# A two-hop graph attention layer on eight cores: finals by tiles, an earlier class wait, and five class tiles on ScalarE in packed chunks

## The chip, the cores and the metric

One Trainium2 chip; the kernel runs on eight of its cores at once, with no traffic between them. The metric is the device time of the slowest core in microseconds (us). Each core has TensorE (PE: matmuls; PEld: its weight loads), VectorE (DVE), ScalarE (ACT), GpSimd (POOL) and SyncE (SP, which here issues every DMA). Engines run apart from each other and meet at semaphores.

## What is computed

A layer norm with ReLU, then an attention layer over a given 0/1 adjacency matrix of 8192 x 8192, used twice (two hops):

```python
h = jnp.maximum(_layernorm(x, axis=-1), 0.0)          # x: 8192 x 256, becomes x below
...
feat_1 = x @ a[:Fdim]
feat_2 = x @ a[Fdim:]
e = jax.nn.leaky_relu(feat_1 + feat_2.T, ALPHA)
att = jnp.where(adj > 0, e, NEG_INF)
U = jax.nn.softmax(att, axis=1)
prop_u = U @ x                                        # first hop
rowsum = jnp.sum(U * P, axis=1)                       # P = 0.5 * U
...                                                   # feat: from x, prop_u, rowsum, soft threshold
pu = U @ feat                                         # second hop
feat_odd2 = feat - coe[3] * pu
feat_even2 = pu + feat_odd2 * rowsum[:, None]
feat_odd2 = coe[0] * feat_odd2 + (1.0 - coe[0]) * h0
out = coe[1] * feat_even2 + (1.0 - coe[1]) * feat_odd2
```

The layer's output is added to the input x of the layer norm.

## The kernel before

**Division.** Four cores share one half of the rows (4096 "own" rows), and each of the four has 64 of the 256 feature columns. A core needs feat for all 8192 rows in the second hop, so it does the first hop for all rows, and the second for its own 4096.

**Masks.** Leaky ReLU has two branches. For a pair of nodes the sign of feat_1 + feat_2 decides which branch holds, its *class*. With the class known, exp(e) splits into a row factor and a column factor, so each hop is two matmuls on 0/1 masks: mask 1 is "edge, class positive", mask 2 is "edge, class negative". TensorE loads a 128 x 128 block of a mask as weights and streams 132 (first hop) or 128 (second hop) columns of values.

**Chunks.** The adjacency arrives in 128 chunks of 2 MB (two halves of 1 MB each), in the order in which they are used, into a ring of six half slots. Chunks 0 to 63 are the other half's rows, in four blocks of 1024 rows (chunk = 4 column tiles, 128 x 1024 each); chunks 64 to 127 are the own rows, in eight blocks r = 0 to 7 of 512 rows (chunk = 8 column tiles, 128 x 512 each). Below, "place g" is a chunk's number (0 to 7) within its own-row block: chunk c = 64 + 8r + g.

**One chunk c, by engine.**
- ScalarE: `class_edge(c)` makes some class tiles (`act_share(c)`: 1 of 4, or 3 of 8), L541; `edge_half(2c)`, `edge_half(2c+1)` turn the two halves of f32 adjacency to bytes, L549. Its order is: edges of c, class tiles of c+1, edges of c+1, and so on. At the end of a block it also takes the sums out of PSUM (`take_sums`, L609/L610, and `take_unit`, L625).
- VectorE: `mask1(c)` (L785), the first compare of c+1 (L772), `mask2(c)` (L791), the other compares of c+1, and in some chunks `pack(c)` (L850, L853, L856), which packs the two masks to one bit each for the second hop at the end.
- TensorE: first hop of chunk c (L1028, L1030), then, for own rows, second-hop matmuls whose column values are known already (L1002, L1004).
- SyncE: issues the loads of the ring; half i waits until the half that held its slot has been turned to bytes (`edge_done`). Halves 16 to 19 find unused slots; half 20 is the first that waits for a slot of the steady ring, that of half 14, the first half of chunk 7.

ScalarE's edges of chunk c wait until `mask2(c-2)` is done, because there are two edge buffers. Its class tiles for c wait for the same event, though the class buffer of that parity is free once `mask1(c-2)` is done: mask 2 does not read it.

**Packed chunks.** The second hop needs feat of all own rows; where it isn't known yet when a chunk passes, the masks are packed (`PACKS`, 20 chunks): 64, 66, 68, 70 in block 0; 73, 75, 77, 79; 81, 83, 85; 91, 93, 95; 99, 101; 109, 111; 117; 127.

**The end.** After the last chunk VectorE unpacks batch after batch (`unpack`, L875, L877), TensorE does the 36 missing second-hop steps from them, ScalarE takes each finished unit (512 rows, 4 tiles of 128 x 64) out of PSUM, and VectorE makes its final (`combine` with part 1: L396, L405, L406, L407, L410): add the low parts, two products with row factors, their sum, and the sum with the rows that GpSimd prepared. Each of these five waits for the one before. Finals of units 0 to 2 stand between unpacks, those of 3 to 7 behind the last one. ScalarE may take a unit only when the unit before has been added (`added_done`), since the low parts have one buffer. SyncE stores each unit. Part 0 of `combine` runs on GpSimd inside the chunk loop.

Nothing is scheduled by a planner: each engine runs its own list, in the order in which the code is written.

Of the kernel before, what the change touches and what calls it, by code (L numbers as in the profile page):

```python
# [24 lines left out]
ALU = mybir.AluOpType  # L25
# [18 lines left out]
NCH2 = OB * CPB  # L44
# [20 lines left out]
UR, UT = IB_B, IB_B // P  # L65
GROUPS = NB_B
# [20 lines left out]
PACKS = [(r, g - CPO) for r in range(GROUPS) for g in chunk_order(r) if g >= CPO and not known(r, 2 * (g - CPO) + 1)]  # L90
# [88 lines left out]
def own_pair(c):  # L179

    b, g = chunk(c)[0] - OB, chunk(c)[1]
    return (b, chunk_order(b)[g] - CPO) if b >= 0 else None
# [5 lines left out]
    return NCH2 + r * CPB_B + chunk_order(r).index(CPO + g)  # L188


def compares(c):

    return (JG - ACT_K) * min(c, NCH2) + (JG_B - ACT_K_B) * max(c - NCH2, 0)


def act_compares(c):

    return ACT_K * min(c, NCH2) + ACT_K_B * max(c - NCH2, 0)


def mask_slot(c):
# [7 lines left out]
def act_share(c):  # L209

    jts = chunk(c)[4]
    return range(jts - (ACT_K if c < NCH2 else ACT_K_B), jts)


def build_program():
# [14 lines left out]
    with es:  # L230
        def sb(name, shape, dt=F32):
            return es.enter_context(nc.sbuf_tensor(name, shape, dt))

        def sem(name):
            return es.enter_context(nc.semaphore(name))
# [16 lines left out]
        feat_own = sb("feat_own", [P, OT, FO])  # L252
# [7 lines left out]
        f1, f2, thr, big, q, qp, q1, q1p, q2, q2p, p, pp, pr, ppr, empty, rsum, rstd, nbias, ki = (  # L260
            nodes[:, i, :] for i in range(19))
# [4 lines left out]
        c1, nc3, k2, k0, k_a, om0, om1 = (small[:, 9 + i:10 + i] for i in range(7))  # L266
# [26 lines left out]
        o_sb = edge[:, :, :].rearrange("p s c -> p (s c)").bitcast(F32).rearrange("p (s t f) -> p s t f", s=GROUPS, f=FO)  # L293
# [23 lines left out]
        S = {n: sem(n) for n in names}  # L317
# [51 lines left out]
        def unit_sums(n):  # L369

            return sums[:, n % 2, IT_B:IT, :, 0:FO], low[:, IT_B:IT, :, 0:FO]

        def combined(n):

            return (S["comb_done"], n + 1) if n < GROUPS else (S["v_final_done"], n - GROUPS + 1)

        steps_of = {"comb_chain": 0, "v_comb_chain": 0}

        def combine(eng, n, chain):

            part, r = divmod(n, GROUPS)
            sl = slice(OT + r * UT, OT + (r + 1) * UT)
            so, lo = unit_sums(n)
            ts = slice(0, UT) if chain == "comb_chain" else slice(UT, 2 * UT)
            ta, tb, cu, row = t1[:, ts, :], t2[:, ts, :], d1[:, ts], feat_own[:, r * UT:(r + 1) * UT, :]

            def then(op):  # L390
# [7 lines left out]
            if part == 0:

                eng.wait_ge(S["post_done"], OB + r + 1)  # L400
                then(eng.tensor_scalar(cu, ki[:, sl], nc3, c1, ALU.mult, ALU.add))
                for factor in (pr, ppr, empty):
                    then(eng.tensor_tensor(factor[:, sl], factor[:, sl], cu, ALU.mult))
                then(eng.tensor_tensor(row, row, spread(ki[:, sl], UT), ALU.mult))
            then(eng.tensor_tensor(ta, so[:, :, 0, :], spread(pr[:, sl], UT), ALU.mult))  # L405
            then(eng.tensor_tensor(tb, so[:, :, 1, :], spread(ppr[:, sl], UT), ALU.mult))  # L406
            then(eng.tensor_tensor(ta, ta, tb, ALU.add))  # L407
            if part == 1:
                eng.wait_ge(S["rows_done"], r + 1)
            then(eng.tensor_tensor(row if part == 0 else o_sb[:, r, :, :], row, ta, ALU.add))  # L410
            eng.sem_inc(combined(n)[0], 1)

        POST_OPS = 40

# [99 lines left out]
        def _(act):  # L514
# [14 lines left out]
            def class_edge(c):  # L529
                b, g, it, rows, jts = chunk(c)  # L530
                if c == 0:
                    act.wait_ge(S["f_first"], 4)
                if c == 2:
                    act.wait_ge(S["q_done"], 2)
                if g == 0:
                    act.wait_ge(f1row_in[b % 2], 16 * (b // 2 + 1))
                if c >= 2:
                    act.wait_ge(S["mask_done"], 2 * (c - 1))
                for k in act_share(c):
                    j = first_tile(c) + k  # L540
# [116 lines left out]
        def _(dve):  # L657
            def then(op, chain, i):
                op.then_inc(chain, 1)
                dve.wait_ge(chain, i)  # L660
# [134 lines left out]
            chain = S["gm_chain"]  # L795
# [472 lines left out]
```

## Time and profile before

| | us |
|---|---|
| median of three runs | 1022.37 (1021.67 to 1025.26) |
| the profiled execution, whole time | 1023.94 |
| its span (slowest core, 6) | 1022.1 |
| spans of the eight cores | 1012.0 to 1022.1 |
| first mask of the own rows (chunk 64) | 484.4 after the start |
| last mask (chunk 127) | 925.8 |
| last matmul | 1008.6 |

All times below are from the start of the span on core 6. The profile is one execution; busy shares are averages over stages that have different limits, so the stages are read one by one. Columns of a view are named where its first rows stand. "[0.31 <-DVE cmp L772]" behind a row means that its engine sat idle for 0.31 us before it, and that the named instruction ended the wait.

### The profile page before, as it was taken

How to read it: one execution, taken by the hardware profiler on the slowest of the kernel's cores; microseconds unless marked ns; L12 is line 12 of the kernel's file. 1: busy time of each engine (PE TensorE's matmuls, PEld its weight loads, DVE VectorE, ACT ScalarE, POOL GpSimd, SP SyncE). 2: the span in 40 equal slices, each digit the busy share in tenths (PEclk: the TensorE clock that was granted, in tenths of full speed). 3: DMA queues.
4: the chain of work that ended last, by engine and by line, in shares of the span. 5: the costliest groups of instructions: out<-in, count | busy, mean ns of one | idle time of the engine just before them, and what ended most of it. 6: DMA issues, size and time to landing. Idle time of an engine off the chain costs nothing.

```text
span 1022.1 us, 31188 instructions; the slowest of 8 cores (1012.0 to 1022.1 us)
## 1 busy us (share of the span) xinstructions
PE 819.8 (80%) x12525; PEld 804.5 (79%) x12525; DVE 861.6 (84%) x1308; ACT 745.0 (73%) x701; POOL 515.7 (50%) x634
## 2 busy tenths in 40 slices
PE   2975767767676766676869888998989999999994
PEld 2874767757676766676869888898979999999994
DVE  5999999888779767986999989889796979796667
ACT  4785998867877778787969878886978878891011
POOL 2450000691088007900694848584765838487772
PEclk9999999979987999799879999998989999999997
DMA  8996399999999999999999989999998989890000
GB/s 261 329 331 209 127 309 343 322 338 326 343 325 344 329 340 312 346 342 325 307 343 299 345 276 297 347 314 330 285 323 247 340 290 340 315 334 12 3 13 32
DMA packets 43430, 288.57 MB, mean 282 GB/s; under 512 B 5078, under 2 KB 6166, under 8 KB 9622
## 3 DMA queue, kind: packets, MB, share of 16 engines
q1 hardware_dynamic: 43286, 286.58, 84.5%
q8 instruction: 99, 1.62, 0.6%
q14 instruction: 45, 0.37, 0.2%
HBM read 284.43 MB, written 2.13 MB: 280 GB/s over the span
## 4 chain that ended last, share of the span: by engine, by line
DVE 28%; PE 26%; DMA 23%; issue 11%; ACT 11%; DVEq 1%; POOL 1%; SPq 0%; ACTq 0%; POOLq 0%
DMA adjb<-adj 21%; ACT edge L549 7%; PE acc L1030 7%; PE acc L1002 7%; PE acc L1004 7%; PE acc L1028 7%; DVE cmp L772 6%; DVE m L791 5%; DVE m L785 5%; ACT cmp L541 2%; DMA w<-x 1%; DVE um L708 1%; DVE h_own L791 1%; DVE h_own L785 1%; DVE low L671 1%
## 5 line engine op out<-in xcount | busy, mean ns | idle before, releaser
L1028 PE MATMUL acc<-w,m 128*128 128x132 f16 x3520 | 468.1, 230 | 150.1 <-DVE m L791 137.2
L549 ACT ACTIVATE edge<-adjb 128x2048 uint8<-128x2048 f32 x248 | 465.0, 1907 | 58.7 <-DMA adjb<-adj 58.4
L1028 PEld LDWEIGHTS acc<-w,m 128*128 128x128 fp8e4 x3520 | 367.6, 105 | 162.0 <-issue 161.8
L1030 PE MATMUL acc<-w,m 128*128 128x132 f16 x3520 | 468.4, 233 | 0.4 <-issue 0.4
L1030 PEld LDWEIGHTS acc<-w,m 128*128 128x128 fp8e4 x3520 | 359.1, 102 | 0.1
L772 DVE TENSOR_SCALAR cmp<-f1row,nodes 128x512 uint8<-128x512 f32 (+1 forms) x512 | 345.8, 716 | 0.3 <-DVE small L804 0.2
L541 ACT ACTIVATE cmp<-f1row,nodes 128x512 uint8<-128x512 f32 (+1 forms) x256 | 197.7, 826 | 70.3 <-DVE m L791 55.0
L785 DVE SCALAR_TENSOR_TENSOR m<-cmp,edge 128x1024 uint32<-128x1024 uint32 x110 | 146.4, 1331 | 95.5 <-ACT edge L549 75.3
L1140 POOL TENSOR_TENSOR sums<-sums,low 128x528 f32<-128x528 f32 (+1 forms) x12 | 20.4, 1697 | 351.5 <-ACT low L610 351.5
L791 DVE SCALAR_TENSOR_TENSOR m<-edge,m 128x1024 uint32<-128x1024 uint32 x110 | 149.2, 1356 | 0.0
L1004 PE MATMUL acc<-w,m 128*128 128x128 f16 x1184 | 136.1, 219 | 0.0
L1002 PE MATMUL acc<-w,m 128*128 128x128 f16 x1184 | 136.1, 219 | 0.0
L1002 PEld LDWEIGHTS acc<-w,m 128*128 128x128 fp8e4 x1184 | 115.8, 98 | 0.0
L1004 PEld LDWEIGHTS acc<-w,m 128*128 128x128 fp8e4 x1184 | 115.8, 98 | 0.0
L1028 PE MATMUL acc<-w,h_own 128*128 128x132 f16 x576 | 71.8, 222 | 8.0 <-DVE h_own L791 8.0
L1030 PE MATMUL acc<-w,h_own 128*128 128x132 f16 x576 | 71.9, 226 | 0.0
L1028 PEld LDWEIGHTS acc<-w,h_own 128*128 128x128 fp8e4 x576 | 57.8, 100 | 8.2 <-issue 8.2
L625 ACT ACTIVATE sums<-acc 128x512 f32<-128x512 f32 x16 | 9.7, 604 | 64.2 <-PE acc L1004 35.0
L1030 PEld LDWEIGHTS acc<-w,h_own 128*128 128x128 fp8e4 x576 | 56.2, 98 | 0.3 <-issue 0.2
L1004 PE MATMUL acc<-w,h_own 128*128 128x128 f16 x448 | 51.6, 219 | 0.0
L1002 PE MATMUL acc<-w,h_own 128*128 128x128 f16 x448 | 51.6, 219 | 0.0
L1002 PEld LDWEIGHTS acc<-w,h_own 128*128 128x128 fp8e4 x448 | 43.8, 98 | 0.0
(215 smaller groups left out, 1199.6 us busy)
## 6 DMA issues: line engine op xcount, KB each, us to landing
adjb<-adj SPq DMA_DIRECT2D x248, 1024.0 KB, 13.3
w<-x SPq DMA_DIRECT2D x7, 1024.0 KB, 19.1
w<-adj SPq DMA_DIRECT2D x4, 1024.0 KB, 19.7
feat_own<-adj SPq DMA_DIRECT2D x2, 1024.0 KB, 27.2
pk<-adj SPq DMA_DIRECT2D x2, 1024.0 KB, 27.1
f1row<-f_scratch SPq DMA_DIRECT2D x4, 512.0 KB, 10.7
f1row<-f_scratch SPq DMA_DIRECT2D x8, 256.0 KB, 9.7
w<-x SPq DMA_DIRECT2D x2, 512.0 KB, 5.3
```

Source lines behind the costliest of these rows:

```text
L541: act.activation(cmp[:, c % 2, k * rows:(k + 1) * rows], f1row[:, b % 2, 0:rows], ACT.Relu, bias=big[:, j:j + 1], scale=CLASS_SCALE)\
L549: act.activation(edge[:, c % 2, i % 2 * (CH // 2):(i % 2 + 1) * (CH // 2)], half_of(i), ACT.Relu, scale=CLASS_SCALE).then_inc(S["edge_done ...
L671: dve.bn_stats(stats[:, g * XG + i, :], x_tiles(g, i, 1)[:, 0, :]).then_inc(S["stats_done"], 1)
L708: dve.scalar_tensor_tensor(junk[:, n % JUNK_SLOTS, :], x_tiles(g, t % XG, 1)[:, 0, :], 1.0, a_row[:, k * F:(k + 1) * F], ALU.mult, ALU.mul ...
L772: dve.tensor_scalar(cmp[:, c % 2, k * rows:(k + 1) * rows], f1row[:, b % 2, 0:rows], thr[:, j:j + 1], MASK_BYTE, ALU.is_gt, ALU.mult).then ...
L785: dve.scalar_tensor_tensor(masks1[mask_slot(c)].bitcast(U32), cmp[:, c % 2, :].bitcast(U32), MASK_BITS, edge[:, c % 2, :].bitcast(U32), AL ...
L791: dve.scalar_tensor_tensor(masks2[mask_slot(c)].bitcast(U32), edge[:, c % 2, :].bitcast(U32), MASK_BITS, masks1[mask_slot(c)].bitcast(U32) ...
L1002: pe.matmul(acc[:, bank, c0:c0 + 2 * FO], mask1, w2[:, j, 0, :], start=(first and t % 2 == 0), stop=False, skip_group_check=True)
L1004: return pe.matmul(acc[:, bank, c0 + 2 * FO:c0 + 4 * FO], mask2, w2[:, j, 1, :], start=False, stop=(final and t % 2 == 1), skip_group_chec ...
L1028: pe.matmul(acc[:, i, 0:2 * W], masks1[mask_slot(c)][:, cs].bitcast(F8), w1[:, j, 0, :], start=first, stop=False, skip_group_check=True)
L1030: last = pe.matmul(acc[:, i, 2 * W:4 * W], masks2[mask_slot(c)][:, cs].bitcast(F8), w1[:, j, 1, :], start=False, stop=final, skip_group_ch ...
L1140: then(pool.tensor_tensor(so, so, low[:, 0:it, :, :], ALU.add))
```

## The change

Three edits.

1. *Class tiles.* In the 20 packed chunks ScalarE makes five of the eight class tiles, not three, and VectorE three, not five. All other chunks keep their split. The counters that others wait for follow (`compares`, `act_compares`).
2. *Class wait.* ScalarE's class tiles of chunk c wait for `mask1(c-2)`, not for `mask2(c-2)`. Edges wait as before.
3. *Finals.* The last step of a unit is `finish` on VectorE: one add, then per tile of 128 x 64 two `scalar_tensor_tensor` (multiply by the row factor, then add), eight in all, straight into the output tile. `combine` keeps GpSimd's part alone.

```diff
-ACT_K, ACT_K_B = 1, 3
+ACT_K, ACT_K_B, ACT_K_PACK = 1, 3, 5
...
+def act_tiles(c):
+
+    return ACT_K if c < NCH2 else ACT_K_PACK if own_pair(c) in PACKS else ACT_K_B
...
-    return range(jts - (ACT_K if c < NCH2 else ACT_K_B), jts)
+    return range(jts - act_tiles(c), jts)
...
+        def finish(dve, r):
...
+            n = GROUPS + r
+            so, lo = unit_sums(n)
+            row, to = feat_own[:, r * UT:(r + 1) * UT, :], o_sb[:, r, :, :]
+            dve.wait_ge(S["taken_done"], 2 * (n + 1))
+            dve.tensor_tensor(so, so, lo, ALU.add).then_inc(S["added_done"], 1)
+            dve.wait_ge(S["added_done"], n + 1)
+            dve.wait_ge(S["rows_done"], r + 1)
+            for t in range(UT):
+                j = OT + r * UT + t
+                dve.scalar_tensor_tensor(to[:, t, :], so[:, t, 0, :], pr[:, j:j + 1], row[:, t, :], ALU.mult, ALU.add)\
+                    .then_inc(S["v_comb_chain"], 1)
+            for t in range(UT):
+                j = OT + r * UT + t
+                dve.wait_ge(S["v_comb_chain"], UT * r + t + 1)
+                dve.scalar_tensor_tensor(to[:, t, :], so[:, t, 1, :], ppr[:, j:j + 1], to[:, t, :], ALU.mult, ALU.add)\
+                    .then_inc(S["v_final_done"], 1)
...
-                    act.wait_ge(S["mask_done"], 2 * (c - 1))
+                    act.wait_ge(S["mask_done"], 2 * (c - 2) + 1)
...
-                    combine(dve, GROUPS + placed, "v_comb_chain")
+                    finish(dve, placed)
...
-                combine(dve, GROUPS + r, "v_comb_chain")
+                finish(dve, r)
```

ScalarE in own-row block 4, from the edges of chunk 98 to the first class tiles of chunk 101, before (`edge` are the byte edges, `cmp` the class tiles, `adjb` the ring):

```order
L549 ACTIVATE edge<-adjb 128x2048 [waits mask_done,adj_in2]
L549 ACTIVATE edge<-adjb 128x2048 [waits adj_in3]
L541 ACTIVATE cmp<-f1row,nodes 128x512 [waits mask_done]
L541 ACTIVATE cmp<-f1row,nodes 128x512 x2
L549 ACTIVATE edge<-adjb 128x2048 [waits mask_done,adj_in4]
```

and the same rows now, on to chunk 101:

```order
L570 ACTIVATE edge<-adjb 128x2048 [waits mask_done,adj_in2]
L570 ACTIVATE edge<-adjb 128x2048 [waits adj_in3]
L562 ACTIVATE cmp<-f1row,nodes 128x512 [waits mask_done]
L562 ACTIVATE cmp<-f1row,nodes 128x512 x4
L570 ACTIVATE edge<-adjb 128x2048 [waits mask_done,adj_in4]
L570 ACTIVATE edge<-adjb 128x2048 [waits adj_in5]
L562 ACTIVATE cmp<-f1row,nodes 128x512 [waits mask_done]
L562 ACTIVATE cmp<-f1row,nodes 128x512 x2
```

The class tiles of chunk 99 grow from three to five (one and two, now one and four), ahead of that chunk's edges; those of chunk 100, which is not packed, stay three. The wait's name stays, its value is one lower.

VectorE behind the last unpack, finals of two units, before (`sums` and `low` are the parts taken from PSUM, `edge` now holds the output tiles):

```order
L396 TENSOR_TENSOR sums<-sums,low 128x8x64 [waits taken_done]
L405 TENSOR_TENSOR t<-sums,nodes 128x256 [waits v_comb_chain]
L406 TENSOR_TENSOR t<-sums,nodes 128x256 [waits v_comb_chain]
L407 TENSOR_TENSOR t<-t 128x256 [waits v_comb_chain]
L410 TENSOR_TENSOR edge<-feat_own,t 128x256 [waits v_comb_chain,rows_done]
L396 TENSOR_TENSOR sums<-sums,low 128x8x64 [waits v_comb_chain,taken_done]
```

and now:

```order
L421 TENSOR_TENSOR sums<-sums,low 128x8x64 [waits taken_done]
L426 SCALAR_TENSOR_TENSOR edge<-sums,nodes,feat_own 128x64 [waits added_done,rows_done]
L426 SCALAR_TENSOR_TENSOR edge<-sums,nodes,feat_own 128x64 x3
L431 SCALAR_TENSOR_TENSOR edge<-sums,nodes,edge 128x64 [waits v_comb_chain] x4
L421 TENSOR_TENSOR sums<-sums,low 128x8x64 [waits taken_done]
```

Four dependent instructions on 256 columns became eight on 64, of which the last four each wait for one that stands four places ahead. `rows_done` moved from the last of the group to the first.

## Rows read from the trace of the kernel before

**Rows 1.** Windows: stretch, length, busy PE, PEld, DVE, ACT, POOL (x count), PEclk, DMA, GB/s.
```profile
480.00:760.00 280.00, 241.79 (x3977) 239.91 (x3978) 253.84 (x323) 228.51 (x227) 186.91 (x240) 0.94 0.96 315
760.00:943.00 183.00, 182.17 (x3140) 181.90 (x3139) 148.90 (x198) 138.90 (x142) 118.34 (x164) 0.99 0.82 274
```
**Rows 2.** Waits, 480 to 760: us, times, longest; the last row 760 to 1010.
```profile
PE acc L1028 <- DVE m L791: 29.2, 8, 8.8
...
ACT edge L549 <- DMA adjb<-adj: 5.8, 5, 2.1
...
PE acc L1002 <- DVE cmp L877: 0.5, 1, 0.5
```
**Rows 3.** Windows of 10 us near the start, same columns as rows 1.
```profile
110.00:120.00 10.00, 6.25 (x105) 5.94 (x103) 9.46 (x13) 9.00 (x9) 0.00 (x0) 1.00 0.01 2
...
140.00:150.00 10.00, 6.33 (x106) 6.21 (x107) 9.46 (x14) 8.99 (x8) 0.00 (x0) 1.00 1.01 313
```
**Rows 4.** Timeline of ScalarE, chunk 7: start, us, instruction, count, idle before.
```profile
118.84 1.15 ACT L541 ACTIVATE cmp<-f1row,nodes 128x1024 uint8<-128x1024 f32 x1 [0.29 <-DVE m L791]
119.89 3.69 ACT L549 ACTIVATE edge<-adjb 128x2048 uint8<-128x2048 f32 x2
```
**Rows 5.** Timeline of ScalarE, block 4: edges of 98, class tiles of 99.
```profile
720.99 3.73 ACT L549 ACTIVATE edge<-adjb 128x2048 uint8<-128x2048 f32 x2
724.59 1.96 ACT L541 ACTIVATE cmp<-f1row,nodes 128x512 uint8<-128x512 f32 x3
```
**Rows 6.** Timeline of VectorE there: masks 1 of 99 and 101, compares before 101.
```profile
730.32 1.23 DVE L785 SCALAR_TENSOR_TENSOR m<-cmp,edge 128x1024 uint32<-128x1024 uint32 x1 [1.08 <-ACT edge L549]
...
743.86 2.74 DVE L772 TENSOR_SCALAR cmp<-f1row,nodes 128x512 uint8<-128x512 f32 x4
746.91 1.23 DVE L785 SCALAR_TENSOR_TENSOR m<-cmp,edge 128x1024 uint32<-128x1024 uint32 x1 [0.31 <-DVE cmp L772]
```
**Rows 7.** Timeline, block 0: ScalarE's edges of 66, VectorE's mask 1 of 66, compares of 70.
```profile
493.36 3.71 ACT L549 ACTIVATE edge<-adjb 128x2048 uint8<-128x2048 f32 x2
...
497.53 1.23 DVE L785 SCALAR_TENSOR_TENSOR m<-cmp,edge 128x1024 uint32<-128x1024 uint32 x1 [0.31 <-DVE cmp L772]
...
527.50 3.29 DVE L772 TENSOR_SCALAR cmp<-f1row,nodes 128x512 uint8<-128x512 f32 x4
```
**Rows 8.** Timeline of VectorE, finals: unit 0 and the unpack behind, units 3 to 7.
```profile
979.92 1.22 DVE L396 TENSOR_TENSOR sums<-sums,low 128x512 f32<-128x512 f32 x1
...
984.38 0.54 DVE L875 TENSOR_SCALAR m<-pk 128x512 uint32<-128x512 uint32 x1 [0.34 <-DVE edge L410]
...
1002.86 1.21 DVE L396 TENSOR_TENSOR sums<-sums,low 128x512 f32<-128x512 f32 x1
...
1010.33 0.69 DVE L396 TENSOR_TENSOR sums<-sums,low 128x512 f32<-128x512 f32 x1 [0.27 <-DVE edge L410]
1011.22 0.42 DVE L405 TENSOR_TENSOR t<-sums,nodes 128x256 f32<-128x256 f32 x1 [0.20 <-DVE sums L396]
...
1013.56 0.69 DVE L396 TENSOR_TENSOR sums<-sums,low 128x512 f32<-128x512 f32 x1 [0.27 <-DVE edge L410]
...
1019.34 0.43 DVE L410 TENSOR_TENSOR edge<-feat_own,t 128x256 f32<-128x256 f32 x1 [0.17 <-DVE t L407]
```
**Rows 9.** Timeline of ScalarE there: unit 5 taken out of PSUM.
```profile
1011.28 0.60 ACT L625 ACTIVATE sums<-acc 128x512 f32<-128x512 f32 x1 [2.15 <-DVEq L397]
1011.77 0.59 ACT L625 ACTIVATE low<-acc 128x512 f32<-128x512 f32 x1
```
**Rows 10.** Timeline of VectorE near 83 us: instructions of 64 columns.
```profile
83.34 0.22 DVE L884 TENSOR_TENSOR nodes<-nodes 128x64 f32<-128x64 f32 x1
83.48 0.31 DVE L885 TENSOR_SCALAR w<-nodes 128x64 f16<-128x64 f32 x1
...
84.40 1.30 DVE L892 SCALAR_TENSOR_TENSOR w<-w,nodes 128x64 f16<-128x64 f16 x4
```
**Rows 11.** Timeline of TensorE: its last matmul.
```profile
1008.36 0.22 PE L1004 MATMUL acc<-w,adjb 128*128 128x128 f16 x1
```

More of the change, by code:

```diff
@@ L188, in stored_chunk @@
     return NCH2 + r * CPB_B + chunk_order(r).index(CPO + g)
+def act_tiles(c):
+    return ACT_K if c < NCH2 else ACT_K_PACK if own_pair(c) in PACKS else ACT_K_B
 def compares(c):
-    return (JG - ACT_K) * min(c, NCH2) + (JG_B - ACT_K_B) * max(c - NCH2, 0)
+    return sum(chunk(i)[4] - act_tiles(i) for i in range(c))
 def act_compares(c):
-    return ACT_K * min(c, NCH2) + ACT_K_B * max(c - NCH2, 0)
+    return sum(act_tiles(i) for i in range(c))
 def mask_slot(c):
@@ L373, in combined @@
         def combined(n):
-            return (S["comb_done"], n + 1) if n < GROUPS else (S["v_final_done"], n - GROUPS + 1)
-        steps_of = {"comb_chain": 0, "v_comb_chain": 0}
+            return (S["comb_done"], n + 1) if n < GROUPS else (S["v_final_done"], UT * (n - GROUPS + 1))
+        steps_of = {"comb_chain": 0}
         def combine(eng, n, chain):
-            part, r = divmod(n, GROUPS)
+            r = n
             sl = slice(OT + r * UT, OT + (r + 1) * UT)
             so, lo = unit_sums(n)
-            ts = slice(0, UT) if chain == "comb_chain" else slice(UT, 2 * UT)
+            ts = slice(0, UT)
             ta, tb, cu, row = t1[:, ts, :], t2[:, ts, :], d1[:, ts], feat_own[:, r * UT:(r + 1) * UT, :]
@@ L397, in combine @@
             eng.sem_inc(S["added_done"], 1)
[L398 to L404, printed above, removed]
+            eng.wait_ge(S["post_done"], OB + r + 1)
+            then(eng.tensor_scalar(cu, ki[:, sl], nc3, c1, ALU.mult, ALU.add))
+            for factor in (pr, ppr, empty):
+                then(eng.tensor_tensor(factor[:, sl], factor[:, sl], cu, ALU.mult))
+            then(eng.tensor_tensor(row, row, spread(ki[:, sl], UT), ALU.mult))
             then(eng.tensor_tensor(ta, so[:, :, 0, :], spread(pr[:, sl], UT), ALU.mult))
@@ L407, in combine @@
             then(eng.tensor_tensor(ta, ta, tb, ALU.add))
-            if part == 1:
-                eng.wait_ge(S["rows_done"], r + 1)
-            then(eng.tensor_tensor(row if part == 0 else o_sb[:, r, :, :], row, ta, ALU.add))
+            then(eng.tensor_tensor(row, row, ta, ALU.add))
             eng.sem_inc(combined(n)[0], 1)
+        def finish(dve, r):
[15 more added lines that the diff above has]
+                    .then_inc(S["v_final_done"], 1)
         POST_OPS = 40
```

## The prediction, made before the changed kernel ran

> **What bounds the kernel now.** I read the trace by stages, first the windows of the three own-row stretches, then the waits of TensorE in them, then single timelines.
>
> Up to chunk 64 the loads bound it. From 140 us on the DMA engines are busy all the time (share 1.01 in 140 to 150) [rows 3], and ScalarE waits for data. Earlier there is a hole: in 110 to 120 they carry nothing (0.01). SyncE has issued what has a slot of its own and waits for the first slot of the steady ring, which comes free when the first half of chunk 7 is turned to bytes, at 119.89 + half of 3.69 = 121.7 [rows 4].
>
> From chunk 64 to 759 us VectorE and ScalarE set the pace by turns. TensorE is busy for 241.8 of 280 us [rows 1]; most of its idle time is 29.2 us in eight waits for mask 2 [rows 2]. In places g = 1 to 3 of a block VectorE waits for ScalarE's edges, as at mask 1 of chunk 99 (idle 1.08, ended by an edge) [rows 6]; from place 4 on it runs without a gap but the 0.31 us after its own compares, as at mask 1 of 101.
>
> From 760 to the last matmul TensorE bounds: busy 182.2 of 183 us [rows 1], and to 1010 it waits for VectorE once, 0.5 us [rows 2]. What VectorE or ScalarE save there is worth nothing until TensorE ends.
>
> The last matmul starts at 1008.36 [rows 11]; VectorE writes its last result at 1019.34 + 0.43 = 1019.77 [rows 8]; the span ends at 1022.1, some 2.3 us later, after the store. So 11.2 us of VectorE stand behind TensorE, and 1002.86 to 1019.77 are five finals in a row at 3.24 us each in the quiet part (1010.33 to 1013.56).
>
> **The change part by part.**
>
> *Class wait.* In the start ScalarE's class tile of chunk 7 begins at 118.84, ended by a mask of VectorE, and takes 1.15; its edges follow at 119.89 [rows 4]. That mask 2 is the event on which the edges wait too, so before, class and edges came one after the other behind it. Now the class tile runs ahead, and the edges start at the event: 118.84 in place of 119.89, 1.05 us earlier. The hole in the loads ends 1.05 us earlier, and since the loads are saturated from there to chunk 64, the gain is carried to 484 us. In even chunks two more ScalarE instructions (`high`) stand between, so there the gain can be larger; I bound it by twice the row's. Bounds 0 (if ScalarE is not free earlier) to -2.1; I take **-1.2**, nearest to the row. Behind this wait on ScalarE only its own list is queued; SyncE's list moves with the edges. In the own rows the earlier class tiles feed mask 1 where VectorE is late itself, so nothing there by itself.
>
> *Class tiles.* ScalarE pays 2 x 0.65 = 1.3 us per packed chunk (1.96 us for three) [rows 5]; VectorE saves 2 x 0.42 to 0.82, as four compares took 2.74 before chunk 101 and 3.29 before chunk 70 [rows 6, 7]: 1.4 to 1.6 us where GpSimd works beside it. What counts is which of them mask 1 of that chunk waits for.
> - Places 2 and 3, ScalarE late. For chunk 99: its class tiles follow the edges of 98 at once (720.99 + 3.73 ends as 724.59 starts) [rows 5], and its edges follow at once. Mask 1 waits for them already [rows 6], so it moves by the full **+1.3**. The same pattern stands at 83 and 91, so 3 x 1.3 = +3.9. Chunk 75 lies between the kinds, 0 to 1.3: +0.7. In block 0, edges of 66 end at 493.36 + 3.71 = 497.07 and mask 1 starts at 497.53, gated by VectorE's own compares [rows 7]: nearly tied, so 66 and 68 cost 0 to 2.6 together; I take +2.1. Sum **+6.7**.
> - Places 4 to 7, VectorE late: chunk 70 saves 1.6, and 77, 85, 93, 101 some 1.35 each. Sum **-7.0**. Chunks 79 and 95 save as much, but TensorE is then busy with the chunk before and ScalarE waits for its sums: hidden. 64, 73, 81 stand behind waits for data or for TensorE: hidden. 109, 111, 117, 127 lie in the stretch that TensorE bounds.
> The two sums meet at the masks that TensorE waits for: **-0.3**, taken as 0. Bounds: -7 (all savings, no cost) and +6.7 (all cost, savings hidden). Everything behind mask 1 on VectorE's list moves with it: next compare, mask 2, pack; TensorE waits for mask 2. On SyncE the loads wait for edges, so ScalarE's 1.3 us delay them as well; in this stretch ScalarE waits for data for 5.8 us in all [rows 2], so the loads lead and this is hidden; it would cost the same 1.3 again if that lead were gone.
>
> *Finals.* Before, one unit took: add 0.69, handoff 0.20, then four dependent instructions, 3.24 in all [rows 8]. Now: add 0.69, handoff 0.20, and eight of 64 columns. No row shows this form (two f32 tensors of 64 columns and a per-row scalar). A two-tensor f32 instruction of 64 columns took 0.22 us and the next one started 0.14 after it; four strided f16 ones took 1.30 together, up to 0.32 each [rows 10]. So eight take 1.1 to 2.6; I take 0.14 to 0.17 each, 1.3 in all, since these tiles are contiguous f32 as the first row's. A unit is then 0.69 + 0.20 + 1.3 + 0.1 = **2.3**, with bounds 2.1 and 3.6. ScalarE sets a floor of the same size: it starts to take a unit 0.26 us after the add before it (1011.02 to 1011.28), needs 1.08 [rows 9], and hands over in some 0.2, so 0.69 + 0.26 + 1.08 + 0.2 = 2.2.
>
> The Trainium skill ("VectorE: DVE Perf Modes", section on the TRN2 errata) says that each VectorE instruction on SBUF pays a fixed latency, so that many small tiles pay it per tile, and gives (N + 151)/0.96 ns for an f32 two-tensor instruction. By it eight of 64 cost 8 x 224 = 1.79 us against 4 x 424 = 1.70 before, so the edit would gain the handoffs alone. The rows agree with the durations (0.22; 0.42 for 256 columns), while the next start after 0.14 speaks for overlap where nothing is waited for.
>
> Now the end as a chain. Finals 0 to 2 stand between unpacks at 4.46 us each (979.92 to 984.38), stretched by GpSimd's work; they become 1.22 + 0.2 + 8 x 0.14 to 0.22 stretched by 1.4, some 3.0 to 3.9, so VectorE reaches unit 3 by 1.5 to 4.2 us earlier: 998.7 to 1001.4, I take 1000. Unit 3, still beside GpSimd, 3.3 (before 4.2); units 4 to 7 at 2.3 to 2.8. That ends at 1000 + 3.3 + 4 x 2.5 = 1013.3. TensorE's own end forbids less: 1008.0 (its 0.5 us wait goes) + 0.2 + 1.1 + 0.2 + 2.2 = 1011.7. Against 1019.77 this is **-6.4**, bounds -8 and, with slow small tiles and the late start, -3.3.
>
> *Sum.* -1.2 + 0 - 6.4 = -7.6. The profiled execution took 1023.94, 1.57 over the median of the runs shown; 1023.94 - 7.6 = 1016.3, and on the median's scale **1014.8**.
>
> **The rivals.**
> 1. *ScalarE's cost stays, VectorE's saving is hidden.* For it: ScalarE runs back to back in places 1 to 3, and TensorE, busy for 86% of the stretch [rows 1], may take over as the bound just where VectorE gets faster. Against: mask 1 of 101 waits for VectorE's compares alone. Sum -7.6 + 6.7: 1021.5, no change that can be told.
> 2. *The relief shows, the cost doesn't*, if the earlier class tiles give ScalarE a lead that lasts through places 1 to 3. For: ScalarE idles 51 us of this 280 us stretch [rows 1]. Against: its list there starts from TensorE's sums, which the wait doesn't move. -7.6 - 7 gives 1007.8.
> 3. *Small tiles gain the handoffs alone* (no overlap between the eight). The Trainium skill's rule above would come out so. Tail -3.3, so 1014.8 + 3.1 = 1017.9.
> 4. *ScalarE becomes the bound.* It is busy 228.5 of 280 us [rows 1]; 16 packed chunks before 759 add 21 us. If its idle time before class tiles in places 4 to 7 is below 1.3 us, each packed chunk delays its edges and with them mask 1, and no saving counts: 1014.8 + 21 = 1035.8, and 1020 to 1036 where some chunks escape. For: half of that idle is gone as soon as VectorE is faster. Against: the same 51 us of idle time. It decides once edges of chunks 77, 85, 93 end after VectorE's compares.
>
> **How the numbers follow.** Forecast 0.52, rival 1 0.16, rival 2 0.12, rival 3 0.12, rival 4 0.08. A measurement of this kernel tells about 0.5% (5.1 us) from no change, so faster means below 1017.3. The forecast's own range is 1011 to 1019 (tail -3.3 to -8, start 0 to -2.1, loop 2 either way); I count 0.05 of it as no change. Faster: 0.47 + 0.12 = 0.59; same: 0.05 + 0.16 + 0.12, and a little from rival 4's near end, 0.34; slower 0.07. The range takes in rivals 1 and 3 and part of 2: 1008.5 to 1022.
>
> **What would show it.** Start: first load after the hole about 1 us earlier, mask 1 of chunk 64 at about 483 on core 6. Loop: mask 1 of 83, 91 and 99 with a longer wait for edges (2.4 in place of 1.1), the compares before 85, 93, 101 shorter by 1.35, TensorE's idle time from 480 to 760 about as before (38 us). Last matmul near 1007. Tail: finals spaced 2.2 to 2.5 us, the span ending 7 us behind the last matmul, not 13.5. The prediction is wrong if the last matmul moves by more than 3 us either way, or if the small tiles are spaced over 0.25 us.

## The result, and the profile after

| | before | after |
|---|---|---|
| median, us | 1022.37 | 1010.04 (1008.94 to 1012.91) |
| ratio | | 0.9878 [0.985, 0.9907], so -12.3 us |
| profiled execution, whole time | 1023.94 | 1009.21 |
| spans of the eight cores | 1012.0 to 1022.1 | 1001.6 to 1007.7 |

Forecast were 1014.8 and -7.6. Square brackets behind a ratio are its 95% interval. The slowest core was 6 before and is 4 now, so landmarks are compared as means over the eight cores (us from the start of the span):

| | before | after | moved |
|---|---|---|---|
| mask 1 of chunk 64 starts | 481.4 | 480.7 | -0.7 |
| mask 2 of chunk 102 ends | 755.2 | 750.1 | -5.1 |
| mask 2 of chunk 127 ends | 921.5 | 913.0 | -8.5 |
| last matmul ends | 1004.3 | 995.1 | -9.2 |
| span ends | 1017.9 | 1004.7 | -13.2 |

The tail gave 4.0; 8.5 came between chunk 64 and the last matmul, where the forecast had nothing. The windows and waits of core 4, as [rows 1, 2]:

```profile
480.00:760.00 280.00, 246.69 (x4078) 244.60 (x4077) 240.98 (x298) 253.25 (x263) 187.46 (x240) 0.94 0.98 318
...
760.00:943.00 183.00, 183.00 (x3206) 182.97 (x3204) 145.73 (x200) 137.34 (x144) 123.86 (x184) 1.00 0.80 267
```
```profile
PE acc L1049 <- DVE m L812: 21.6, 8, 10.1
PE acc L1049 <- DVE h_own L812: 9.0, 3, 4.8
```

Work moved from VectorE (253.8 to 241.0) to ScalarE (228.5 to 253.3), and TensorE idles 33.3 us in the stretch, not 38.2.

Class wait, ScalarE at chunk 7, as [rows 4]:

```profile
116.28 1.90 ACT L570 ACTIVATE edge<-pk 128x2048 uint8<-128x2048 f32 x1
118.08 1.14 ACT L562 ACTIVATE cmp<-f1row,nodes 128x1024 uint8<-128x1024 f32 x1
119.13 3.71 ACT L570 ACTIVATE edge<-adjb 128x2048 uint8<-128x2048 f32 x2
```

The idle time before the class tile is gone; ScalarE now runs back to back, and its own work, not the event, sets the edges. Mean of the cores: edges of chunk 7 at 119.43 before and 118.18 after, those of chunk 10 at 137.5 and 134.8.

Class tiles, VectorE at chunks 99 and 101, as [rows 6]:

```profile
726.25 1.31 DVE L806 SCALAR_TENSOR_TENSOR m<-cmp,edge 128x1024 uint32<-128x1024 uint32 x1 [3.09 <-ACT edge L570]
...
739.77 1.37 DVE L793 TENSOR_SCALAR cmp<-f1row,nodes 128x512 uint8<-128x512 f32 x2
741.45 1.30 DVE L806 SCALAR_TENSOR_TENSOR m<-cmp,edge 128x1024 uint32<-128x1024 uint32 x1 [0.31 <-DVE cmp L793]
```

Mask 1 of 99 waits 3.09 us for the edges instead of 1.08 (part of it is VectorE's own shorter compares), and the compares before 101 take 1.37 us instead of 2.74.

Finals, VectorE, unit 3 and 4 and the end, as [rows 8]:

```profile
991.14 0.88 DVE L421 TENSOR_TENSOR sums<-sums,low 128x512 f32<-128x512 f32 x1
992.19 1.76 DVE L426 SCALAR_TENSOR_TENSOR edge<-sums,nodes,feat_own 128x64 f32<-128x64 f32 x4 [0.17 <-DVE sums L421]
993.87 1.77 DVE L431 SCALAR_TENSOR_TENSOR edge<-sums,nodes,edge 128x64 f32<-128x64 f32 x4
995.56 0.68 DVE L421 TENSOR_TENSOR sums<-sums,low 128x512 f32<-128x512 f32 x1
996.41 0.87 DVE L426 SCALAR_TENSOR_TENSOR edge<-sums,nodes,feat_own 128x64 f32<-128x64 f32 x4 [0.17 <-DVE sums L421]
997.20 0.87 DVE L431 SCALAR_TENSOR_TENSOR edge<-sums,nodes,edge 128x64 f32<-128x64 f32 x4
997.99 0.69 DVE L421 TENSOR_TENSOR sums<-sums,low 128x512 f32<-128x512 f32 x1
...
1004.50 0.87 DVE L431 SCALAR_TENSOR_TENSOR edge<-sums,nodes,edge 128x64 f32<-128x64 f32 x4
```

Units in the quiet part are 2.43 us apart (995.56 to 997.99), and eight small tiles take 1.58 (996.41 to 997.99), 0.20 each. Unit 3 takes 4.42: its eight take 3.37. GpSimd works until 995.36, beside nearly all of unit 3; before, it ended 2.56 us into that unit's 4.23.

### The profile page after: what moved, and what is told of

The parts are those of the page before. It is cut to its first block, busy times and chain, and to the rows that moved or that the text cites. A ratio compares the mean times of both kernels' runs of the same rounds, so it can differ in the third digit from the quotient of the medians.

```text
span 1007.7 us, 31204 instructions; the slowest of 8 cores (1001.6 to 1007.7 us)
## 1 busy us (share of the span) xinstructions
PE 810.0 (80%) x12525; PEld 795.1 (79%) x12525; DVE 837.2 (83%) x1300; ACT 767.7 (76%) x741; POOL 514.5 (51%) x634
## 4 chain that ended last, share of the span: by engine, by line
PE 30%; DMA 25%; ACT 16%; DVE 16%; issue 10%; DVEq 0%; POOL 0%; SPq 0%; ACTq 0%; POOLq 0%
DMA adjb<-adj 24%; ACT edge L570 10%; PE acc L1051 8%; PE acc L1049 8%; PE acc L1023 7%; PE acc L1025 7%; ACT cmp L562 4%; DVE m L812 3%; DVE cmp L793 3%; DVE m L806 2%; DMA w<-x 1%; PE acc L996 1%; DVE um L729 1%; ACT w L607 1%; DVE edge L431 1%
## 5 line engine op out<-in xcount | busy, mean ns | idle before, releaser
L1049 PE MATMUL acc<-w,m 128*128 128x132 f16 x3520 | 458.5, 228 | 148.4 <-DVE m L812 136.2
L1049 PEld LDWEIGHTS acc<-w,m 128*128 128x128 fp8e4 x3520 | 362.9, 103 | 159.8 <-issue 159.7
L1051 PE MATMUL acc<-w,m 128*128 128x132 f16 x3520 | 458.8, 231 | 0.0
L1051 PEld LDWEIGHTS acc<-w,m 128*128 128x128 fp8e4 x3520 | 354.0, 101 | 0.0
L793 DVE TENSOR_SCALAR cmp<-f1row,nodes 128x512 uint8<-128x512 f32 (+1 forms) x472 | 323.9, 723 | 0.4 <-DVE small L825 0.2
L562 ACT ACTIVATE cmp<-f1row,nodes 128x512 uint8<-128x512 f32 (+1 forms) x296 | 222.1, 815 | 11.9 <-DVE m L806 10.7
L1023 PEld LDWEIGHTS acc<-w,m 128*128 128x128 fp8e4 x1184 | 115.8, 98 | 0.0
L1025 PEld LDWEIGHTS acc<-w,m 128*128 128x128 fp8e4 x1184 | 115.7, 98 | 0.0
L1049 PEld LDWEIGHTS acc<-w,h_own 128*128 128x128 fp8e4 x576 | 57.7, 100 | 9.5 <-issue 9.5
L1051 PEld LDWEIGHTS acc<-w,h_own 128*128 128x128 fp8e4 x576 | 56.1, 97 | 0.0
L630 ACT ACTIVATE sums<-acc 128x264 f32<-128x264 f32 (+1 forms) x24 | 11.1, 461 | 49.7 <-PE acc L1051 49.7
```

What stands on the lines that cost most here:

```text
L630: act.activation(sums[:, b % 2, hs, :, :], high_part, ACT.Copy).then_inc(S["sums_out"], 1)
L793: dve.tensor_scalar(cmp[:, c % 2, k * rows:(k + 1) * rows], f1row[:, b % 2, 0:rows], thr[:, j:j + 1], MASK_BYTE, ALU.is_gt, ALU.mult).then ...
L1023: pe.matmul(acc[:, bank, c0:c0 + 2 * FO], mask1, w2[:, j, 0, :], start=(first and t % 2 == 0), stop=False, skip_group_check=True)
L1025: return pe.matmul(acc[:, bank, c0 + 2 * FO:c0 + 4 * FO], mask2, w2[:, j, 1, :], start=False, stop=(final and t % 2 == 1), skip_group_chec ...
L1049: pe.matmul(acc[:, i, 0:2 * W], masks1[mask_slot(c)][:, cs].bitcast(F8), w1[:, j, 0, :], start=first, stop=False, skip_group_check=True)
L1051: last = pe.matmul(acc[:, i, 2 * W:4 * W], masks2[mask_slot(c)][:, cs].bitcast(F8), w1[:, j, 1, :], start=False, stop=final, skip_group_ch ...
```

## Where the loop gained: TensorE's clock behind two waits

The granted clock shows it. Before, core 6, in the 7 us behind the waits for chunks 94 and 102 (columns as [rows 1]; PEclk is the third number from the end):

```profile
700.00:707.00 7.00, 5.52 (x51) 5.55 (x52) 6.69 (x9) 5.55 (x5) 2.50 (x3) 0.51 1.00 327
758.00:765.00 7.00, 5.87 (x54) 5.90 (x55) 6.69 (x10) 5.60 (x6) 2.24 (x2) 0.52 1.00 341
```

and after, core 4, behind the same waits:

```profile
698.00:705.00 7.00, 6.23 (x109) 6.26 (x110) 6.69 (x10) 6.26 (x7) 3.96 (x4) 1.00 0.99 304
752.00:759.00 7.00, 5.75 (x101) 5.78 (x102) 6.69 (x9) 6.28 (x7) 2.27 (x3) 1.00 0.99 335
```

Half as many matmuls ran in the first pair: 1.2 GHz against 2.4. Before, TensorE had sat idle for 3.6 us ahead of 94, after for 1.7. Chunk 95 ends block 3, and ScalarE takes that block's sums ahead of edges on which chunk 97 waits. The first row below is TensorE's start on chunk 94 and the second ScalarE's take of the sums, before (core 6):

```profile
701.48 0.27 PE L1028 MATMUL acc<-w,h_own 128*128 128x132 f16 x1 [3.61 <-DVE h_own L791]
...
713.50 0.39 ACT L609 ACTIVATE sums<-acc 128x264 f32<-128x264 f32 x1 [4.53 <-PE acc L1030]
```

after (core 4):

```profile
698.77 0.22 PE L1049 MATMUL acc<-w,h_own 128*128 128x132 f16 x1 [1.73 <-DVE h_own L812]
...
708.21 0.39 ACT L630 ACTIVATE sums<-acc 128x264 f32<-128x264 f32 x1 [3.88 <-PE acc L1051]
```

From one to the other 12.0 us before and 9.4 after. The time from the end of one chunk's mask 2 to the next one's, median of eight cores, summed by the groups that the prediction made (worked out from the traces):

```
chunks                                        before -> after
66, 68, 75, 83, 91, 99 (forecast +6.7)         +8.5
70, 77, 85, 93, 101    (forecast -7.0)         -8.6
79, 95                 (forecast hidden)       -1.5
97 and 105 (7.83 -> 5.71 and 9.84 -> 7.10)     -4.9
all others from 65 to 107                      -1.8
sum                                            -8.3
```

The two groups of the forecast cancel, as it said. The gain is elsewhere: 3.3 in chunks that it called hidden or didn't count, and 4.9 in 97 and 105, the second chunks of blocks 4 and 5, whose edges wait for the sums of a block that TensorE finished at half clock.

## Experiments

Theory A: the loop gained because TensorE's idle times were shifted, so that its clock no longer fell behind the waits for 94 and 102. Rival B: masks come earlier because VectorE is relieved, and the clock is a side effect. Four runs took the change apart.

**finals_only:** the kernel before with `finish` alone.

> The kernel before with the new finals alone. The prediction's term: the tail shrinks by 6.4 us (bounds 3.3 to 8), so -6.4 in all. The reading of the traces of before and after: the last matmul ends as before or 0.5 earlier and the span ends 9.5 us behind it instead of 13.5, so -4 to -4.5; finals in the quiet part 2.4 apart, the small tiles 0.20 apart. If the finals were to gain the whole -12.3, the stretch up to the last matmul would have to move too, which nothing in this edit touches.

Ratio 0.9949 [0.9934, 0.9965], so -5.2 us (3.6 to 6.8). Mean of the cores: from mask 2 of 127 to the last matmul 82.1 instead of 82.8, from there to the span's end 9.5 instead of 13.6; together -4.8. The tail's term was too large by about 1.6.

**wait_only:**

```diff
-                    act.wait_ge(S["mask_done"], 2 * (c - 1))
+                    act.wait_ge(S["mask_done"], 2 * (c - 2) + 1)
```

> The kernel before with the earlier class wait alone. The prediction's term: -1.2 (bounds 0 to -2.1), all of it before chunk 64 (mask 1 of chunk 64 earlier by that, mean of the cores). Theory A (the loop gained because TensorE's idle times were cut so that its granted clock no longer fell to half near 700 and 758 us, through the class tiles): -0.7 to -1.2, the half-clock stretches near 700 and 758 still there. Rival B (ScalarE's class tiles were late everywhere, and an earlier class tile relieves VectorE's mask 1): part of the -8 up to the last matmul appears here already, -3 or more.

Ratio 0.9988 [0.9976, 1.0], so -1.2 us (0 to 2.5). Edges of chunk 7 start at 118.06 (119.43 before), those of chunk 10 at 134.7 (137.5). Seven of the eight cores still show half clock behind the wait for 94; chunks 97 and 105 take 6.74 and 8.70. That speaks against B, as far as an earlier class tile is meant; relief by fewer compares isn't in this run. (In finals_only, whose loop is that of the kernel before, they take 6.91 and 8.54: what the clock costs differs from run to run.)

**tiles_only:**

```diff
-ACT_K, ACT_K_B = 1, 3
+ACT_K, ACT_K_B, ACT_K_PACK = 1, 3, 5
...
-    return range(jts - (ACT_K if c < NCH2 else ACT_K_B), jts)
+    return range(jts - act_tiles(c), jts)
```

> The kernel before with five class tiles on ScalarE in the packed chunks, and the old wait. The prediction's term: 0 (bounds -7 and +6.7). Theory A: TensorE's waits for chunks 94 and 102 get shorter as in the kernel after (1.7 and 1.4 to 2.0 instead of 3.6 and 2.9) and the one for 84 longer, the half clock near 700 and 758 goes, -6 to -8 at the last matmul. Rival C (the two edits need each other): with the old wait the two further class tiles, 1.3 us, stand between mask 2 of chunk c-2 and the edges of c in the packed chunks, so mask 1 comes 1.3 later also in places 4 to 7, and the edit alone gains nothing: -1 to +7.

Ratio 0.9934 [0.992, 0.9949], so -6.8 us. No core has half clock behind 94 or 102; chunks 97 and 105 take 5.71 and about 7.1 as in the kernel after. Rival C falls: the tiles don't need the wait.

**wait_tiles:** both, with the old finals.

> The kernel after without its new finals. The prediction's terms: -1.2 + 0 = -1.2. Reading of the traces: -8 to -9 at the last matmul, with the old tail of 13.5 us, so -8 to -9 in all. If the gain of the loop were an accident of the one profile, -1 to -3.

Ratio 0.9923 [0.9908, 0.9938], -7.9 us. The parts add up within their intervals: -5.2 and -7.9 make -13.1, against -12.3 for the whole. In the two kernels with the new tiles A and B still fall together, so the next run adds work and takes nothing away.

**warm_before:** the kernel before, and idle matmuls ahead of two waits.

```diff
+                for i in range({94: 50, 102: 42}.get(c, 0)):
+                    pe.matmul(acc[:, i % 4, 264:396], w1[:, 0, 0, 0:P], w1[:, 0, 0, :], start=False, stop=False,
+                              skip_group_check=True)
                 pe.wait_ge(S["mask_done"], 2 * (c + 1))
```

> The kernel before, and nothing of the change: only 50 idle matmuls (132 columns, into unused columns of the accumulator) ahead of TensorE's wait for chunk 94 and 42 ahead of the one for chunk 102. At 0.056 us each they fill 2.8 of the 3.5 us and 2.35 of the 3.3 us that it sits idle there. Theory A (the granted clock falls to half after these two idle times, and that costs the time): the half-clock stretches near 700 and 757 us go, mask 2 of 102 comes 54.5 us after that of 94 instead of 57.1 (mean of the cores), mask 2 of 127 comes 162.8 to 163.4 after that of 102 instead of 166.3, and the whole is 5 to 6 us faster. Rival B (masks come earlier by the relief, the clock is a side effect): work is added and none removed, so 0, or slower by up to 1.

Ratio 0.9946 [0.993, 0.9961], so -5.6 us (4.0 to 7.2), from 92 matmuls that compute nothing that is used. Core 4: the idle matmuls, TensorE's start on 94, ScalarE's take of the sums:

```profile
701.21 3.04 PE L1012 MATMUL acc<-w 128*128 128x132 f16 x50
704.98 0.22 PE L1031 MATMUL acc<-w,h_own 128*128 128x132 f16 x1 [0.74 <-DVE h_own L791]
...
714.42 0.39 ACT L609 ACTIVATE sums<-acc 128x264 f32<-128x264 f32 x1 [1.95 <-PE acc L1033]
```
```profile
703.00:710.00 7.00, 6.26 (x110) 6.12 (x107) 6.69 (x9) 5.07 (x5) 2.86 (x3) 1.00 1.00 325
757.00:764.00 7.00, 6.31 (x111) 6.16 (x109) 6.69 (x9) 4.85 (x5) 4.30 (x6) 1.00 1.01 317
```

9.4 us from start to sums, as in the kernel after, at full clock. Mask 2 of 102 follows that of 94 by 54.2 us (57.1 before), and chunks 97 and 105 take 5.70 and 6.38. From mask 2 of 102 to that of 127 it is 163.8 (166.3 before, 165.7 to 165.9 in wait_only and finals_only), a little more than expected. Theory A is shown for this pair of waits. The four kernels that leave the class tiles' split alone give a scale: over their 32 cores, 94 to 102 takes 54.2 to 54.3 us in the 11 without half clock there, 56.3 to 56.7 in the 15 with 3.4 us of it, and 57.5 to 57.8 in the 6 with 6.8. Core 4 before was one of the 11, and was the fastest core (1012.0).

**warm_after:** the kernel after, with `{69: 160, 76: 66, 84: 88, 100: 30}` in the same place.

> The kernel after, with idle matmuls ahead of TensorE's waits for chunks 69 (160, 9.0 of 10.1 us idle), 76 (66, 3.7 of 4.6), 84 (88, 4.9 of 5.9) and 100 (30, 1.7 of 2.7), where its clock still falls to half. Theory A: the matmuls behind the waits for 76 and 84 run some 3.8 and 4.1 us at half clock, 1.9 and 2 us lost; from 84 to 94 TensorE never waits, so the 2 us lost at 84 come back, -2 (up to -4 with 76), about 1006 to 1008. If VectorE and ScalarE set the pace behind these waits, the wait for 94 grows by the same 2 us and nothing is gained: 0.

Ratio 0.9892 [0.9869, 0.9915], no gain over after (0.9878, and 0.9885 in after_again below). No core had half clock between 500 and 640 any more, and yet, counted from mask 1 of 64, mask 2 of 78, 86 and 94 came only 0.65 to 0.8 us earlier than in after_again. TensorE's lead there ends in waits at other chunks (71, 78, 86). So half clock costs little where VectorE and ScalarE are late anyway; behind 94 and 102 it costs because the block's sums stand behind it. Beyond that, the wait for 102 was long enough in five cores to bring half clock back near 755, and 105 took 8.70.

**late_places:** the kernel after, five tiles only in places 4 to 7.

```diff
-    return ACT_K if c < NCH2 else ACT_K_PACK if own_pair(c) in PACKS else ACT_K_B
+    return ACT_K if c < NCH2 else ACT_K_PACK if own_pair(c) in PACKS and chunk(c)[1] >= 4 else ACT_K_B
```

> The kernel after, with five class tiles on ScalarE only in packed chunks of places 4 to 7 (68, 70, 77, 79, 85, 93, 95, 101, 109, 111, 117, 127); those of places 0 to 3 keep three. By the prediction's terms the costs of 83, 91 and 99 (1.3 each), 75 (0.7) and 66 (about 1) go and the savings stay: -5 to -6 against after, 1004 to 1005. Rival D (in places 1 to 3 TensorE, not mask 1, carries the time, so the 1.3 us are covered by its backlog of masks): within 1 us of after, with TensorE's idle times shifted back from the wait for 84 to those for 94 and 102; where these are long enough for the clock to fall there again, up to +3.

Ratio 0.9856 [0.9835, 0.9877]. Against after_again (below) the chunks whose cost was undone give back what they had paid (91 from 7.61 to 6.03, 99 from 7.61 to 6.20; -8.2 with 66, 75 and 83), but others get longer by 5.4 in all (88 from 4.65 to 5.60, 94 from 8.15 to 8.65, 103 from 5.60 to 6.32). -2.8 is left up to chunk 107, two thirds of it around 83, and at the last mask -1.1 (mean of the cores). So the costs are real, and most of what one saves by undoing them is lost one block on. It is neither the forecast's -5 nor nothing.

**xh_on_act:** the kernel after; ScalarE scales h0 for units 4 to 7 in one instruction (`act.activation(xh[:, 1, 1, :, :], xh[:, 1, 1, :, :], ACT.Copy, scale=k0)`), and GpSimd adds it without its own multiply.

> The kernel after, with one step of GpSimd's work in the tail (h0 times k0 for units 4 to 7, four instructions of 1.2 to 1.4 us and a handoff of 0.3 each) made by ScalarE in one instruction, while it idles. GpSimd's list then ends some 6 us earlier (989 instead of 995.4 on core 4). Theory (small tiles and unpacks on VectorE are stretched only while GpSimd works): the final of unit 3 takes 2.5 to 3.2 us instead of 4.4, the unpack ahead of it gets shorter, and the end moves by -2 to -3.5. Rival (they are stretched by what stands beside them on VectorE or by TensorE's reads): GpSimd ends earlier and unit 3 still takes 4.4, 0.

GpSimd's last instruction and unit 3 on core 4:

```profile
993.30 0.72 POOL L1237 TENSOR_TENSOR feat_own<-feat_own,t 128x256 f32<-128x256 f32 x1
```
```profile
995.71 0.68 DVE L421 TENSOR_TENSOR sums<-sums,low 128x512 f32<-128x512 f32 x1
996.56 0.87 DVE L426 SCALAR_TENSOR_TENSOR edge<-sums,nodes,feat_own 128x64 f32<-128x64 f32 x4 [0.17 <-DVE sums L421]
997.35 0.86 DVE L431 SCALAR_TENSOR_TENSOR edge<-sums,nodes,edge 128x64 f32<-128x64 f32 x4
998.14 0.68 DVE L421 TENSOR_TENSOR sums<-sums,low 128x512 f32<-128x512 f32 x1
```

Unit 3 takes 2.43 instead of 4.42: the stretching is GpSimd's. But from mask 2 of 127 to VectorE's end it is 88.6 instead of 89.4, only -0.8. The finals and unpacks ahead of unit 3 got longer (unit 0 to unit 1 6.9 instead of 6.0), probably because GpSimd's row of two-tensor instructions is denser without the multiplies. The ratio, 0.9863 [0.9843, 0.9883], can't tell 0.8 us.

The last four ran on one chip, with after as the measure; before takes 1026.87 there.

**after_again:** the kernel after, unchanged.

> The kernel after unchanged, as the measure for the three beside it on the same chip: 0.985 to 0.991 of the time before; its half-clock stretches near 575 and 629 us, few behind 735, and a final of unit 3 of 4.4 us.

0.9885 [0.9865, 0.9905].

**late_warm:** late_places, and idle matmuls `{84: 36, 86: 24, 94: 16, 100: 14, 102: 20}`.

> The kernel after with five class tiles only in places 4 to 7, as in late_places, and idle matmuls ahead of TensorE's waits for chunks 84 (36), 86 (24), 94 (16), 100 (14) and 102 (20), so that under 1.2 us of each wait are left. late_places reached mask 2 of chunk 102 some 3.1 us earlier, counted from mask 1 of 64, than the kernel after, and gave 1 to 2 of it back behind, with half-clock stretches near 752 in five cores. Theory A (the loss is the clock's): 266.2 us from mask 1 of 64 to mask 2 of 102, and 162.8 to 164.7 from there to mask 2 of 127 in place of 165.6: 2 to 4 us faster than after, 1 to 2 faster than late_places. Rival (what is given back comes from loads or from the order of chunks 103 to 107): as late_places, 165.6.

0.9861 [0.9841, 0.988]. Mask 1 of 64 to mask 2 of 102 takes 265.7 us (269.1 in after_again), then 164.8 to mask 2 of 127 (163.9): A's size up to 102, not behind. No core has half clock behind 102 any more, yet 102 to 127 still takes 164.8. TensorE idles 2.8 us there (1.9 in after_again), and ScalarE waits 10.4 us for loads (1.4), means of the cores. That points at loads that the faster loop has caught up with, but no run tried it.

**rows_early:** ScalarE scales h0 for all units while it idles behind the last chunk, and GpSimd adds the rows of seven units, not four, ahead of the last block's features.

> The kernel after with GpSimd's rows prepared earlier: ScalarE scales h0 by k0 for all units while it idles behind the last chunk (two instructions of 1.15 us), and GpSimd adds the rows of units 0 to 6, not 0 to 3, ahead of the last block's features. GpSimd's last instruction then comes some 10 us earlier against the last matmul (before it by 13, not by 2.8). Theory (VectorE is stretched only while GpSimd works): units 2 and 3 and the unpacks between them at undisturbed times, the last final ends 4 to 5 us behind the last matmul instead of 7.25, -2.5 to -3.5 in all; TensorE's own end then sets the tail (take-out 1.1, handoffs, one final 2.4). Rival (the rows moved ahead delay the last block's features, and with them TensorE's last steps): the last matmul later by up to 3, 0 in all.

GpSimd ends 13.8 us before the last matmul, and unit 3 takes 2.43. VectorE ends 4.6 us behind the last matmul (7.2 in after_again), and the last matmul isn't later against mask 2 of 127 (82.1 in both). On its slowest core (1) VectorE now waits for ScalarE to take unit 6:

```profile
1001.87 0.60 ACT L646 ACTIVATE sums<-acc 128x512 f32<-128x512 f32 x1 [2.49 <-DVE edge L431]
...
1003.06 0.69 DVE L421 TENSOR_TENSOR sums<-sums,low 128x512 f32<-128x512 f32 x1 [1.05 <-ACT low L646]
```

ScalarE's row names a final of VectorE, but the one that this take needs, unit 4's, had ended at 999.4. What came last was TensorE: its last 32 matmuls, 0.056 us each, are unit 7's and end at 1003.45, so unit 6's end near 1001.65. TensorE sets the tail there. -2.7 by the traces, as expected; the ratio, 0.9877 [0.9852, 0.9903], is too wide to show it alone.

**all_three:** late_warm and rows_early together.

> late_warm and rows_early together. If the two are independent their gains add: -5 to -7 against after, 0.980 to 0.983 of the time before. If the tail's gain needs the loop's end (finals stretched by GpSimd whenever the loop ends), less: 0.985.

0.983 [0.9811, 0.9849], 1010.39 us against 1015.48 for after on that chip: a version that beats both kernels. The tail is the same as in rows_early (4.6). By the medians late_warm gains 2.4 us and rows_early 2.1 against after, and both together 5.1.

## Why the prediction was right or wrong

- **Start, -1.2: right.** The edges behind the hole moved by 1.25 us, and wait_only gave -1.2, with an interval that reaches 0. The lead grows to 2.7 at chunk 10. At mask 1 of chunk 64 the profiles of the result differ by 0.7. From the first edge half of chunk 7 to there it is 360.1 to 366.1 us over all runs, but 362.1 to 362.8 in the first four, which ran on one chip: with the earlier wait mask 1 of 64 starts at 482.0 and 482.9, without it at 484.0 and 483.9. In the next four, on another chip, it is 485.8 to 486.1 against 487.5.
- **Class tiles, taken as 0: near in the two groups, wrong as the sum of the loop.** Each group was 1.6 to 1.8 larger than forecast, and the two misses cancel. Costs were +8.5 where +6.7 was forecast (75 paid 1.8, not 0.7; 83 paid 2.0, not 1.3; 91 and 99 paid 1.41 each), savings -8.6 for -7.0. Chunks 79 and 95, called hidden, gave 1.5, and others 1.8; which of their waits gave way was not tried one by one.
- **The step that failed** is in "what bounds the kernel now": that VectorE and ScalarE set the pace to 759 us, that from 760 TensorE bounds and nothing saved elsewhere counts, and, without saying so, that TensorE's idle time matters only by its length. The PEclk of 0.94 stood in [rows 1], and no term was made of it. Two of the idle times brought TensorE to half clock just when it was to finish a block, and ScalarE and the next block stood behind that. In the profile of before these two chunks hold 4.9 of the 8.3 us; against finals_only, the same loop in another run, it would be 2.6 (6.91 and 8.54 to 5.71 and 7.10). warm_before shows the gain without any relief: its idle matmuls alone gave 5.6 (4.0 to 7.2), the new tiles alone 6.8 (5.1 to 8.0). The rest by chunks, 3.3 (2.6 against finals_only), may be the relief of rival B; no run shows it by itself. By the prediction's own condition, a last matmul that moves by over 3 us, it is wrong there: it moved by 9.2.
- **Finals, -6.4: mechanism right, sizes off.** finals_only gave -4.8 by the traces. Small tiles are 0.20 apart, not 0.14 to 0.17, so a quiet unit takes 2.43 instead of 2.3; this cost the sum nothing, since it took 2.5 for each of units 4 to 7. What it had wrong stands beside GpSimd. Units 0 to 2 take 3.94 to 4.02 where 3.0 to 3.9 was forecast, so VectorE reaches unit 3 1.9 us earlier after the last mask, not 2.9; and unit 3, forecast 3.3, takes 4.42 (4.23 before). The stretching was taken as a factor of 1.4; in unit 3 the small tiles take 0.42 each, twice as long.
- **Rivals.** Rival 1 and rival 4 didn't come: the costs were paid back in places 4 to 7. Rival 2 came nearest in time (1007.8), but by a cause that it didn't name; the cost that it denied is there. Rival 3 (-3.3) lies about as near to the tail's -4.8 as the forecast (-6.4). By its rule from the Trainium skill ("VectorE: DVE Perf Modes", the section on the TRN2 errata) eight small tiles take an estimated 1.79 us; the trace shows 1.58, so a little does overlap, and less than was forecast.
- That the time fell inside the range is partly luck: the loop's gain of 8.5 had no term, and the range reached down to 1008.5 only for rival 2, whose 7 us have another reason; the tail was short by 1.6.

## What to carry to other kernels

Read the granted clock of TensorE behind each of its longer waits, and ask who stands behind the work that it does then: an idle time of 3.5 us ahead of the last two chunks of a block cost up to 3.5 us more than itself (chunks 94 to 102: 54.2 to 57.8 us), and matmuls of no use put into it gave 5.6 us of 1028. Half clock behind the other waits that were filled cost less than 1 us, so try each place by itself. Where VectorE's tail runs beside GpSimd, see whether GpSimd's work can go ahead of it: smaller tiles gave 4.8 us here by the traces, and rows_early another 2.7.

## What the hardware showed

How GpSimd stretches VectorE can be seen instruction by instruction. In unit 3, GpSimd's instructions and two of VectorE's small tiles (core 4):

```profile
992.07 0.73 POOL L1221 TENSOR_TENSOR feat_own<-feat_own,t 128x256 f32<-128x256 f32 x1
992.94 0.73 POOL L1222 TENSOR_TENSOR feat_own<-feat_own,adjb 128x256 f32<-128x256 f32 x1
```
```profile
992.19 0.69 DVE L426 SCALAR_TENSOR_TENSOR edge<-sums,nodes,feat_own 128x64 f32<-128x64 f32 x1 [0.17 <-DVE sums L421]
...
993.68 0.27 DVE L426 SCALAR_TENSOR_TENSOR edge<-sums,nodes,feat_own 128x64 f32<-128x64 f32 x1
```

The tile that starts at 992.19 takes 0.69 instead of 0.28: it ends at 992.88, just behind GpSimd's 992.80. A short one follows it (0.27), and the next waits for the end of GpSimd's following instruction. The Trainium skill ("SBUF — State Buffer", section "Who interferes with whom") says that a VectorE instruction with two SBUF inputs and a GpSimd instruction that reads SBUF hold a shared port pair one at a time, each for its whole length; the trace agrees, with these rows. So two small tiles pass for each of GpSimd's instructions, which start 0.75 to 0.94 us apart here: 0.42 a tile.

Smaller tiles still gained beside GpSimd. Units 0 to 2, which stand beside it in both kernels, took 4.45, 4.44 and 4.88 us before and 3.94, 4.02 and 4.02 after (means of the cores), 0.4 to 0.9 less; in the quiet part it is 0.8. Unit 0 and the unpack behind it after, on core 4, to be read against [rows 8]:

```profile
970.13 1.22 DVE L421 TENSOR_TENSOR sums<-sums,low 128x512 f32<-128x512 f32 x1
...
974.07 0.95 DVE L896 TENSOR_SCALAR m<-pk 128x512 uint32<-128x512 uint32 x1
```

Unit 3 got no shorter because VectorE reaches it earlier and GpSimd does not end earlier (79.6 and 79.4 us after the last mask): its instructions now stand beside 4.22 of the unit's 4.42 us, before beside 2.56 of 4.23.

Not expected either: whether an idle time brings half clock differs from core to core. Before, core 6 idled for 3.6 us ahead of 94 and fell to 1.2 GHz (0.51, above); core 4 idled for the same 3.6 us and kept 2.4:

```profile
700.00:707.00 7.00, 7.00 (x126) 7.00 (x124) 6.58 (x12) 6.11 (x6) 0.00 (x0) 1.00 1.00 342
```

Of the 24 cores of the kernels with that idle time unfilled, three kept the full clock, so two runs of one kernel can differ by 2 to 3.5 us at this wait alone, core by core.
